# Decoder layer on eight cores: cross-attention and feed-forward in one block, with the feed-forward's weights as the moving operand

## The diff under test

The feed-forward is moved into the cross-attention's block, and its work is put into the lists of `cross_orders`. In the first two products the 128 positions of one tile now stand still and the weights move, 512 or 384 columns at a time; each tile has its own norm, products and sum. The hidden values come out with the positions on the partitions and are transposed for the third product. The low part of the hidden values is taken on VectorE instead of GpSimd. The last part of the third weight is rebuilt in the room of the first weight's raw values, and the third weight is turned in whole rows. Six instead of four of the 15 edges go to ScalarE. The last quad of the dot products no longer uses a second pair of banks. The final clearing covers the semaphores of the merged block.

```diff
-STEP_SLOTS, SIGN_SLOTS = 8, 5
-SIGN_STEPS = (4, 7, 10, 13)
+STEP_SLOTS, SIGN_SLOTS = 8, 7
+SIGN_STEPS = (2, 4, 7, 9, 11, 13)
...
+        def up(first):
+            if not todo["up"] or todo["up"][0][0] < first:
+                return False
+            m, side = todo["up"][0]
+            if m % len(CHUNKS) == 0 and not seen(t, "low_x", m // len(CHUNKS)):
+                return False
+            if not seen(t, "exponent", *dots[-1]) or not seen(t, "w2_take", len(TURNS) - 1):
+                return False
+            if m > 1 and not seen(t, ("silu", "hidden")[side], m - 2):
+                return False
+            todo["up"].pop(0)
+            c0, c1 = CHUNKS[m % len(CHUNKS)]
+            return do("pe", t, [("up", m, side)], (c1 - c0) / 512 * 1.75, (("up", m, side), 0.25))
+        if up(len(CHUNKS)):
+            return True
+        if todo["w2_turn"] and seen(t, "max", *scores[-1]) and all(seen(t, "join", turned_parts - 1, b) for b in range(last + 1)) and (
+                todo["w2_turn"][0] < 2 or seen(t, "w2_take", todo["w2_turn"][0] - 2)):
+            g = todo["w2_turn"].pop(0)
+            lone[0] += 1
+            return do("pe", t, [("w2", g)], 0.6, (("w2_turn", g), 0.25))
...
-        if todo["w2_turn"] and seen(t, "exponent", *dots[-1]) and seen(t, "join", turned_parts - 1, last) and (
-                todo["w2_turn"][0] < 2 or seen(t, "w2_take", todo["w2_turn"][0] - 2)):
-            g = todo["w2_turn"].pop(0)
-            return do("pe", t, [("w2", g)], 0.6 * slow, (("w2_turn", g), 0.25))
...
+        joined = all(seen(t, "join", parts - 1, b) for b in range(last + 1))
+        if todo["w3_turn"] and joined and seen(t, "last", NF4_OPS - 1) and (todo["w3_turn"][0] < 2 or seen(t, "w3_take", todo["w3_turn"][0] - 2)):
+            g = todo["w3_turn"].pop(0)
+            return do("pe", t, [("w3", g)], 0.8, (("w3_turn", g), 0.25))
+        if up(0):
+            return True
+        if todo["down"]:
+            m = todo["down"][0]
+            x, n = divmod(m, len(CHUNKS))
+            if joined and seen(t, "low_h", m) and seen(t, "w3_take", len(TURNS) - 1 if x else 2 * n + 1):
+                todo["down"].pop(0)
+                c0, c1 = CHUNKS[n]
+                return do("pe", t, [("down", m)], (c1 - c0) / 512 * 1.75, (("down", m), 0.25))
         return False
...
+        if todo["last"] and seen(t, "w1_take", len(TURNS) - 1):
+            k = todo["last"].pop(0)
+            return do("dve", t, [("last", k, 0)], LAST_OPS[k], (("last", k), 0.15))
...
-def cross_attention(nc, signals, spent, context, a, x1, ident, identb, nf4, rows_dram, nf4_out, w_raw, w1, w2):
+def cross_attention_and_feed_forward(nc, signals, spent, context, a, x1, ident, identb, nf4, rows_dram, nf4_out, w_raw, w1, w2, out, stored):
...
-        passed = sb("passed", [P, STEP_SLOTS, PART], BF16)
+        with Scope(nc, "xp") as planes:
+            passed = planes.sb("passed", [P, STEP_SLOTS, PART], BF16)
+        w3 = sb("w3", [P, FT, D], F32R)
...
+        fxn = context.wq[:].rearrange("p c n -> p (c n)")
+        fx = sb("fx", [P, 2, C, P], F32R)
+        of_queries, of_keys = Q[:].rearrange("p h t -> p (h t)"), K[:].rearrange("p h t -> p (h t)")
+        hh, hl = [space[:, 0:FF] for space in (of_queries, of_keys)], [space[:, FF:2 * FF] for space in (of_queries, of_keys)]
+        fxh, fxl = ([fx[:, i], of_keys[:, 2 * FF + D * i:2 * FF + D * (i + 1)].rearrange("p (c t) -> p c t", c=C)] for i in range(2))
+        sil, hf = E[:, 0:2, :], E[:, 2:4, :]
+        nf4.neg, nf4.pos = w_raw[:, 0, 0:PART], w_raw[:, 0, PART:2 * PART]
+        nf4.lev = w_raw[:, 0, 2 * PART:4 * PART].rearrange("p (l n) -> p l n", l=2)
...
                     rows(u + 2)
             sp.wait_ge(done_in, 16 * (ATT_PARTS - PARTS))
+            for t in range(TILES):
+                sp.wait_ge(y_done, t + 1)
+                sp.dma_start(out[t], x1[:, t, :]).then_inc(stored, 16)
+            sp.wait_ge(stored, 16 * TILES)
...
+            def silu(m):
+                if m == 0:
+                    act.wait_ge(av_done, 4 * QUADS)
+                act.wait_ge(a_ready, m + 1)
+                after(act, hf_done, m - 1)
+                c0, c1 = CHUNKS[m % len(CHUNKS)]
+                nc.scalar.activation(sil[:, m % 2, 0:c1 - c0], up_banks(m)[:, 0, 0:c1 - c0], ACT.Silu).then_inc(sil_done, 1)
+            def high_hidden(m):
+                t, n = divmod(m, len(CHUNKS))
+                act.wait_ge(hT_ready, m + 1)
+                c0, c1 = CHUNKS[n]
+                nc.scalar.activation(hh[t][:, c0:c1], pa[:, 0, 0:c1 - c0], ACT.Copy).then_inc(hh_done, 1)
...
+            def token_norm(t):
+                dve.wait_ge(f_rstd, t + 1)
+                after(dve, f_turned, t)
+                V.tensor_scalar(fxn, x1[:, t, :], fmv[:, t, 0:1], frstd[:, t:t + 1], ALU.subtract, ALU.mult).then_inc(f_xn, 1)
...
+            def hidden(m):
+                dve.wait_ge(b_ready, m + 1)
+                dve.wait_ge(sil_done, m + 1)
+                after(dve, hT_ready, m - 1)
+                c0, c1 = CHUNKS[m % len(CHUNKS)]
+                V.tensor_tensor(hf[:, m % 2, 0:c1 - c0], up_banks(m)[:, 1, 0:c1 - c0], sil[:, m % 2, 0:c1 - c0], ALU.mult).then_inc(hf_done, 1)
+            def low_hidden(m):
+                t, n = divmod(m, len(CHUNKS))
+                dve.wait_ge(hh_done, m + 1)
+                c0, c1 = CHUNKS[n]
+                V.tensor_tensor(hl[t][:, c0:c1], pa[:, 0, 0:c1 - c0], hh[t][:, c0:c1].bitcast(F32), ALU.subtract).then_inc(hl_done, 1)
...
+            def last_part(j):
+                if j == 0:
+                    dve.wait_ge(w1_ready, len(TURNS))
+                    dve.wait_ge(w3_in, 16)
+                else:
+                    dve.wait_ge(last_step, j if j == 1 or j > 27 else j - 1)
+                nf4_operation(nc, CROSS_END, j, part(CROSS_END), nf4).then_inc(last_step, 1)
...
+            def turn_w3(g):
+                if g == 0:
+                    pe.wait_ge(part_joined, len(SUM_BANKS) * (CROSS_END - ATT_PARTS))
+                    pe.wait_ge(last_step, NF4_OPS)
+                after(pe, w3_taken, g - 1)
+                for r in TURNS[g]:
+                    for q in range(4):
+                        at = ((r - TURNS[g][0]) * 4 + q) * P
+                        last = nc.tensor.transpose(ps[:, 1 + g % 2, :].bitcast(BF16)[:, at:at + P],
+                                                   w_raw[:, 2, q * FF + r:q * FF + r + (P - 1) * FT + 1:FT], identb[:])
+                last.then_inc(w3_ready, 1)
...
+            def up(m, side):
+                t, n = divmod(m, len(CHUNKS))
+                if n == 0:
+                    pe.wait_ge(fxl_done, t + 1)
+                if m == 0 and side == 0:
                     pe.wait_ge(exp_done, PAIRS_OF_QUAD * QUADS)
-                after(pe, w2_taken, g - 1)
-                turn_rows(pd[:, g % 2, :], w_raw[:, 1], TURNS[g]).then_inc(w2_ready, 1)
+                    pe.wait_ge(w2_taken, len(TURNS))
+                after(pe, (sil_done, hf_done)[side], m - 1)
+                c0, c1 = CHUNKS[n]
+                k = 0
+                for x in (fxh, fxl):
+                    for c in range(C):
+                        last = mm(up_banks(m)[:, side, 0:c1 - c0], x[t][:, c, :], (w1, w2)[side][:, c, c0:c1], start=k == 0, stop=k == 2 * C - 1)
+                        k += 1
+                last.then_inc((a_ready, b_ready)[side], 1)
...
+            def turn_hidden(m):
+                pe.wait_ge(hf_done, m + 1)
+                if m == 0:
+                    pe.wait_ge(raw_done, QUADS)
+                else:
+                    pe.wait_ge(hl_done, m)
+                for f in range(blocks_of(CHUNKS[m % len(CHUNKS)])):
+                    last = nc.tensor.transpose(pa[:, 0, f * P:(f + 1) * P], hf[:, m % 2, f * P:(f + 1) * P], ident[:])
+                last.then_inc(hT_ready, 1)
...
+            def down(m):
+                t, n = divmod(m, len(CHUNKS))
+                c0, c1 = CHUNKS[n]
+                pe.wait_ge(hl_done, m + 1)
+                pe.wait_ge(w3_taken, len(TURNS) if t else 2 * n + 2)
+                if n == 0:
+                    pe.wait_ge(part_joined, len(SUM_BANKS) * (CROSS_END - ATT_PARTS))
+                for h in (hh, hl):
+                    for f in range(c0 // P, c1 // P):
+                        last = mm(ps[:, t, :], h[t][:, f * P:(f + 1) * P], w3[:, f, :], start=h is hh and f == 0, stop=h is hl and f == FT - 1)
+                if n == len(CHUNKS) - 1:
+                    last.then_inc(y_ready, 1)
...
-                after(pe, exp_done, n - 1 if t == QUADS - 1 and p else n)
+                after(pe, exp_done, n)
...
-                    last = mm(dot_banks(t, p)[:, e, :], K[z, hp, q * P:(q + 1) * P], Q[z, hp, :], start=True, stop=True)
+                    last = mm(pd[:, e, :], K[z, hp, q * P:(q + 1) * P], Q[z, hp, :], start=True, stop=True)
...
```

(152 more changed lines are left out.)

196 lines of the change are left out of this document (19 added, 177 removed).

## The computation

```python
x = x + _L0_attn_ref(_layernorm(x), ...)          # 16 heads
x = x + _L0_xattn_ref(_layernorm(x), ctx, ...)    # 16 heads over 512 channels as positions, softmax
x = x + _L0_ffn_ref(_layernorm(x), weight1, weight2, weight3)

def _L0_ffn_ref(x, weight1, weight2, weight3):
    w1, w2, w3 = nf4_roundtrip(weight1), nf4_roundtrip(weight2), nf4_roundtrip(weight3)
    a = jnp.einsum('bsd,fd->bsf', x, w1)
    b = jnp.einsum('bsd,fd->bsf', x, w2)
    h = jax.nn.silu(a) * b
    return jnp.einsum('bsf,df->bsd', h, w3)
```

## Where the time went without the edit

| what | value |
| --- | --- |
| median time of 3 runs | 467.16 us (465.36 to 481.74) |
| the profiled execution's own time | 462.39 us |
| its span, slowest core | 460.8 us (cores 453.5 to 460.8) |
| TensorE matmul busy | 383.1 us, 83% |
| VectorE busy | 365.5 us, 79% |
| ScalarE busy | 140.7 us, 31% |
| GpSimd busy | 43.1 us, 9% |

### Profiler output for the unedited kernel

The page is one execution under the profiler, slowest core; times in us unless marked ns, Lnnn a source line. Parts: engine busy times, 40 slices in busy tenths (PEclk is TensorE's granted clock), DMA queues, the critical chain, the costliest instruction groups (busy, mean ns, idle before and its releaser), DMA issues. The chain is left out here.

```text
span 460.8 us, 6538 instructions; the slowest of 8 cores (453.5 to 460.8 us)
## 1 busy us (share of the span) xinstructions
PE 383.1 (83%) x1904; PEld 231.9 (50%) x1904; DVE 365.5 (79%) x533; ACT 140.7 (31%) x219; POOL 43.1 (9%) x58
## 2 busy tenths in 40 slices
PE   1878988499979997999976737999899969858975
PEld 1323467475756675677545323433333313528974
DVE  2367789999999989998799969687897964869851
ACT  0210120011220121013122037346756756813650
POOL 1002000011101110011063020000001000100430
PEclk9997999799999998999979856599999989987998
DMA  8588695932115001200628074700000000000001
GB/s 221 191 229 251 226 313 172 272 141 112 72 36 212 0 1 63 91 2 1 198 42 96 6 196 128 231 1 2 23 3 24 2 23 1 25 0 1 2 0 46
DMA packets 14405, 42.15 MB, mean 91 GB/s; under 512 B 4968, under 2 KB 5680, under 8 KB 11684
## 3 DMA queue, kind: packets, MB, share of 16 engines
q1 hardware_dynamic: 13940, 41.38, 30.8%
q10 hardware_dynamic: 432, 0.36, 0.3%
HBM read 34.95 MB, written 2.55 MB: 81 GB/s over the span
## 5 line engine op out<-in xcount | busy, mean ns | idle before, releaser
L1722 PE MATMUL x_ps<-x_passed,x_step_ident 128*128 128x512 bf16 (+1 forms) x198 | 60.1, 376 | 6.7 <-DVE x_passed L1525 5.2
L928 PE MATMUL a_pj<-a_xT,ae_chunks 128*128 128x256 f32 x256 | 59.1, 387 | 1.7 <-DMA ae_chunks<-in_wqk 1.7
L928 PEld LDWEIGHTS a_pj<-a_xT,ae_chunks 128*128 128x128 f32 x256 | 48.6, 194 | 8.7 <-issue 2.1
L1590 DVE TENSOR_REDUCE x_mx<-x_pm 128x2 f32<-128x1024 f32 x28 | 34.2, 1222 | 10.5 <-PE x_pm L1675 10.3
L1525 DVE TENSOR_SCALAR x_passed<-w_raw 128x1408 bf16<-128x1408 bf16 x66 | 30.9, 518 | 13.5 <-PE x_ps L1722 13.5
L882 PE MATMUL a_pj<-ae_chunks,a_xT 128*128 128x512 f32 x64 | 33.7, 686 | 6.7 <-DMA ae_chunks<-in_wg 4.8
L1722 PEld LDWEIGHTS x_ps<-x_passed,x_step_ident 128*128 128x128 bf16 x198 | 18.3, 98 | 41.0 <-issue 30.0
L1442 ACT ACTIVATE x_E<-x_pd 128x1024 f32<-128x1024 f32 x28 | 28.5, 1019 | 25.5 <-PE x_pd L1695 25.3
L1452 ACT ACTIVATE x_signs<-w_raw,x_middles 128x1408 bf16<-128x1408 bf16 x24 | 34.4, 1461 | 1.7 <-DVE w_raw L138 0.9
L882 PE MATMUL a_pj<-ae_wv,a_xT 128*128 128x512 f32 x64 | 29.2, 602 | 0.0
L166 DVE TENSOR_TENSOR a_pos<-a_pos,a_lev 128x1408 bf16<-128x1408 bf16 x30 | 27.3, 910 | 0.0
(11 more groups left out here) (215 smaller groups left out, 667.4 us busy)
## 6 DMA issues: line engine op xcount, KB each, us to landing
ae_chunks<-in_wqk SPq DMA_DIRECT2D x8, 1024.0 KB, 11.4
ae_chunks<-in_wg SPq DMA_DIRECT2D x4, 1024.0 KB, 9.7
ae_wv<-in_wv SPq DMA_DIRECT2D x4, 1024.0 KB, 8.8
a_wo<-in_wo SPq DMA_DIRECT2D x4, 1024.0 KB, 7.5
a_lev<-in_w SPq DMA_DIRECT2D x3, 704.0 KB, 6.8
a_aw<-in_w SPq DMA_DIRECT2D x3, 704.0 KB, 7.3
a_wt<-in_w SPq DMA_DIRECT2D x5, 352.0 KB, 4.5
weights_scratch<-a_wt SPq DMA_DIRECT2D x5, 352.0 KB, 2.3
```

The source lines that it names most:

```text
L928: last = mm(pj[:, j % 2, b * T:(b + 1) * T], w[:, c, j * P:(j + 1) * P], xT[:, c, :], start=c == 0, stop=c == C - 1)
L1590: V.reduce_max(mx[:, u % 2, at:at + 9:8], score_banks(u, p)[:], AX_X).then_inc(pm_done, 1)
L1722: step = mm(level_sum[:, c0:c1], step_ident[:, j], ring[:, n % (SIGN_SLOTS if signed else STEP_SLOTS), c0:c1], start=j == 0, stop=j == STE ...
```

## Expected

TensorE was taken as the bound, its multiplications kept and holes removed. 6.6 + 1.6 + 2.8 + 2.1 + 1.4 - 2.9 - 2 = 9.6 us at best, taken as 9 off 467.16: 458 us, range 448 to 466.

## On the chip

The edit saved 3.1% of the run time.

The kernel after took 451.54 us (median), the kernel before 466.82 us beside it: a ratio of 0.9694 with a 95% interval of 0.9663 to 0.9725. In some executions one die shows a lower clock and everything takes longer (475.1 us at a granted clock of 0.87 in one of the kernel after); these are left out of all ratios.

A forecast was written before the change was run, and what follows sets the result against it.

The forecast's parts named there:

- 2.8 us for idle TensorE in the cross-attention: Stretch before the cross-attention block's end: 2.8 us of idle TensorE would be filled by first-half products and level sums.
- fit beside TensorE: VectorE taking the hidden values' low parts and ScalarE taking level passes should both fit beside TensorE; no time counted.
- The first half's products and the level sums fill these: In one merged block, these would fill TensorE's hole before the first weight product and its idle time before the block's end.
- The hole of 6.6 us: Between last level sum and first weight product, TensorE idles during second half's division, norm and transposes; 6.6 us saved.
- 1.6 us of low clock behind it: In the 5.5 us after the hole, 32 products run at a granted clock of 0.62; 1.6 us saved.
- The last part's wait of 2.1 us: Near the end, the last rebuilt part keeps TensorE waiting; rebuilding it earlier saves 2.1 us.
- Weights as the moving operand, 1.4 us: Feed-forward products: 88 of 512 columns replace 176 of 256, 20.2 us for 21.6, 1.4 us less.
- Transposes of the hidden values, 2.9 us: On TensorE, 22 added transposes at about 0.13 us each at the full clock cost 2.9 us.
- The clearing, 2 us guessed: After the last store, some fifty more semaphores cleared lengthen the tail by 2 us, guessed without a row.
- The strongest other way: Cross-attention: last part's 31 operations and extra sign passes delay row maxima and exponentials; 478 us, slower by over 2%: 0.09.

## Review

### Why the prediction held within its range and was wrong in its terms

The prediction was 458 us, 9 us less than before; the time fell by 14.3 us by the ratio, to 451.54 us, inside the range of 448 to 466 us. The main cause of the outcome is TensorE's idle time, which shrank in three places that need each other: the level sums of the cross-attention end 9.8 us earlier, the feed-forward begins 2.7 instead of 9.4 us after them, and the third weight's turns (its transposes, each followed by a copy on ScalarE) stand among the products. Undoing any one of the three in the changed kernel cost 9.3 us (four edges on ScalarE: 460.8 us), 10.1 us (the feed-forward held back until the last sum is joined: 461.7 us) and 10.1 us (the turns behind all products of the first two weights: 461.7 us), of some 14 us in all. The three are not clean cuts: four edges also put the turns behind the products, and the feed-forward held back began 14.5 us after the sums, 5 us later than the block boundary had left it. With the first two undone together the kernel took 468.8 us, against 466.4 us before. That the time stayed in the range owes something to luck: the sums' earlier end brought 7 us more than its term, and the moving weights and the clearing of semaphores 2.7 us less than theirs.

The stretch from 300 us to the last level sum on the slowest core, in the kernel before, the kernel after and the kernel before with six edges (length, then busy us of PE, PEld, DVE, ACT and POOL, the granted clock, and the DMA's share and GB/s):

```profile
300.00:407.14 107.14, 98.30 (x534) 37.35 (x532) 80.61 (x111) 66.21 (x62) 2.55 (x2) 0.98 0.03 11
...
300.00:401.53 101.53, 100.51 (x555) 39.21 (x552) 89.72 (x128) 79.06 (x72) 2.09 (x2) 0.98 0.05 17
...
300.00:400.40 100.40, 98.70 (x528) 37.20 (x528) 70.94 (x96) 75.20 (x69) 1.27 (x1) 0.99 0.04 13
```

- **The step that failed: 2.8 us for idle TensorE in the cross-attention.** This term was read from the 13 us before the block's end alone. From 300 us to the last sum TensorE had idled 8.8 us before, and idles 1.0 us now; the sums end 9.8 us earlier. That two more edges per part on ScalarE would "fit beside TensorE" was taken as worth nothing. It was worth 7.5 us at the sums' end in the old kernel and 7.4 us in the new one, though in the old one the first product came only 1.9 us earlier (time 461.1 against 466.4 us, more than that accounts for). Seven slots for ScalarE's results instead of five came with the edges; the two were not tried apart.
- **"The first half's products and the level sums fill these": true of the hole behind the sums, not of the gaps among them.** The first tile's products do run while VectorE divides for the second tile. But TensorE's order puts the first product behind the last sum on every core (133.6 against 130.9 us from the block's start). The gaps among the sums closed because the edges came in time: with six edges alone in the old kernel TensorE idled 1.7 us there instead of 8.8 us.
- **The hole of 6.6 us, and 1.6 us of low clock behind it: right.** Both are gone, and with the feed-forward held back both are there again: 8.9 us idle in 20 us and a granted clock of 0.66. In that run TensorE, but for one group of turns, had stood idle from 402.2 to 409.2 us (6.4 us of waits); from 409.2 to 418 us its clock was 0.50, the lower of the two levels (1.2 and 2.4 GHz), and from 421.7 us 1.00 again. The Trainium skill, page "TensorE: Matmul & The Clock Gate", section "What's actually happening", puts it as "the default state is throttled, and activity releases the throttle"; the trace agrees.
- **What filled the rest of the hole was not named.** The prediction spoke of the products; with the turns late, and everything else in place, TensorE still stood idle between the tiles and again for ScalarE's copies, 6.5 us in all against 0.1 us, and from the first product to the last it took 48.7 instead of 37.2 us. The rest of these 11.5 us is the same work taking longer, with a granted clock of 0.50 behind the gap between the tiles and 0.72 from 434 to 440 us. The Trainium skill, page "PSUM — Partial Sum Buffer", section "Engine vs sequencer instructions", says that matmuls start and complete in program order; the trace agrees: in the late place no matmul ran in the 1.57 us for which a turn waited for a copy.
- **The last part's wait of 2.1 us: right,** it is ready at 407.95 us and nothing waits for it. Whether it is also what makes four edges slow stays open: with them it is ready only some 20 us after the sums, and the turns follow later still; with 30 of its 31 operations left out the kernel with four edges took 460.6 us, as with them, but its sums ended 11.7 us later.
- **Weights as the moving operand, 1.4 us: mis-sized.** Eight products of 512 columns take 1.94 us (423.24 to 425.18 us), sixteen of 256 took 1.96 us (four in 0.49 us): nearly nothing. By itself this turn of the operands saves no time; in this kernel it goes with each tile having products of its own, so that one starts without the other.
- **Transposes of the hidden values, 2.9 us: near, by a slip.** The chain of work that ended last counts 0.44 us for four, 2.4 us for 22. The row that the term was read from, eight in 1.94 us at a clock of 0.64, makes 0.155 us each at the full clock and 3.4 us in all, not 0.13 and 2.9.
- **The clearing, 2 us guessed: 3.5 us.** With every semaphore cleared twice the tail grew from 8.6 to 13.9 us.
- **The strongest other way, 478 us through row maxima held up by the last part's operations,** did not occur: TensorE's longest wait for a row maximum after 300 us is 0.4 us, for an exponential 1.3 us.

What stays open: of the 9.8 us by which the sums end earlier, six edges account for some 7.5; the rest was not tried apart. With four edges and the turns put ahead of the second tile's products, 4.8 us to the kernel after remain (456.3 us, with the last part left out); that they lie in the sums is argued from their end, not shown apart.

### What to carry to other kernels

Relieving an engine that feeds the bottleneck is worth more when what comes behind the bottleneck's earlier end can move up too; here six edges in the old kernel gave 5.3 us, the merged block with four edges 5.6 us, and both together 14. When several chains are merged into one in-order queue, look for work that needs little and whose consumer is slow (here transposes with a 2 us copy each), and place it where the queue would otherwise wait; at the end of the queue it cost 10.1 us here, for the gap it no longer filled and for the copies waited for. Idle time should be added up over the whole block, not only over its last stretch.

### What was not expected of the hardware

A semaphore cleared by GpSimd at the end costs 0.074 us, 5.4 us for 72, with nothing beside it (the tail grew from 8.6 to 13.9 us with each cleared twice). ScalarE's copies out of PSUM took twice as long for the weight whose output goes to every fourth value: groups of the kernel after (line, operation, shapes, count, busy us, mean ns, idle before):

```profile
L1563 ACT ACTIVATE x_w<-x_ps 128x1024 fp32r<-128x1024 bf16 x5 | 10.0, 2093 | 0.0
...
L1531 ACT ACTIVATE w_w<-x_pm 128x1024 fp32r<-128x1024 bf16 x3 | 3.1, 1022 | 0.0
```

Both copy 1024 values per partition from PSUM; the third weight (2093 ns) is written with a stride of four values, the second (1022 ns) in rows. No run here changes the stride alone, so the stride as the cause is not shown.
